# A two-layer gated cross-attention kernel: second attention by joined weights, two accumulator copies on VectorE, tile 0's row step one pair later

## The chip, the cores and the metric

The kernel runs on the 8 cores of one Trainium2 chip. Each core computes one batch element by itself; no data passes between cores. The time is device microseconds (us) of the slowest core. A core has a matrix engine (TensorE, PE in the views, with its weight loads as PEld), VectorE (DVE), ScalarE (ACT), GpSimd (POOL), and SyncE (SP), which here only issues transfers. Each engine runs its own instructions in program order and waits on semaphores for the others.

## The reference, cut to what matters

For each batch element x has 256 rows of 128, and the context ctx has 1601 rows of 128.

```python
x = x + tanh(g_xattn[0]) * L0_xattn(layernorm(x), ctx, ctx)      # 16 heads of 8
x = x + tanh(g_ffn[0])   * L0_ffn(layernorm(x))                  # router, top 2 of 8 experts, silu
x = x + tanh(g_xattn[1]) * L1_xattn(layernorm(x), ctx, ctx, side)
x = x + tanh(g_ffn[1])   * L1_ffn(layernorm(x))                  # gate, top 2 of 8 experts, gelu

def L1_xattn(q_in, k_in, v_in, side):                            # one head of 128
    Q = q_in @ Wq.T + bq
    K = k_in @ Wk.T + bk
    V = v_in @ Wv.T + bv
    att = Q @ K.T * 128 ** -0.5 + (beta_risk + beta_prio - beta_impl) * side
    return softmax(att) @ V
```

All experts are computed for all rows and weighted by their (mostly zero) weights.

## The kernel before, in words

**One list of steps.** `program()` (line 141) writes one list of steps, and each engine walks through the whole list and executes its own part of every step. So a step's place in the list fixes the order on every engine. TensorE's products go to PSUM buffers in rings: ring A (pA, three buffers of 512 columns, evacuated mostly by VectorE), ring B (pB, two of 1024, evacuated by ScalarE), ring C (pB again, as four halves, for the experts), and pO, the accumulator of attention outputs. TensorE waits for a ring's buffer to be free, the evacuating engine for it to be full.

**Opening.** Layernorm of x, queries and keys of layer 0 (`query0`, `keys0`), split in two fp16 halves and staged by DMA in stacked form (kst, qst). Values of layer 0 (`values 0 n`). Keys of layer 1 (`keys1`, four chunks: a product L695 and a copy with bias into k1T, L570) and values of layer 1 (`values 1 n`, four blocks of up to four context tiles: products L707, copies L583 on ring B or L1000 on ring A). Beside them run the row maxima of unit 0 (`maxima(0)`: products L741 and L749, maxima by VectorE L1027 and L1031, negated and put into mw by L1047 and L1048).

**Attention of layer 0.** There are 8 units (2 row tiles by 4 groups of heads), each with 13 context tiles in 7 pairs. `attention0` (line 99) writes for each pair: `s2` (transposed scores, products L772, exponential by ScalarE L601), further steps, the maxima of the next unit (L741, L1027), and `weigh` of the pair before (products L786 into pO). `put_max` adds the maxima to the queries (L756, L759, copy L586). After a unit's last pair, `keep_out` copies pO to oTs: by ScalarE (L594) for units 0 to 6, by VectorE (L1056) for unit 7. The next unit's first `weigh` waits for this copy. Two units are turned together (`turn_out`, L793), then `turn_attn` and `project`.

**Tile 0 ahead of time.** The table `FIRST_TILE` (line 91) puts steps of row tile 0 between the pairs of units 6 and 7: project, `norm` (statistics on VectorE, L958 to L963), `root` (reciprocal root on GpSimd, L477), `finish` (y on VectorE, L976), `turn` (TensorE L720, then y16hi, y16lo on VectorE, L991 and L992), `router` (L816, evacuated by L1094), `router_tanh` (L618), `silu` (L1099 to L1101, which round the router's hidden rows to r16), and two value blocks of layer 1.

**GpSimd.** After its staging it splits all expert weights into two fp16 halves (`split`, 12 blocks, three instructions each: L514, L516, L518). A block arrives by DMA from SyncE's queue, which issues the first one behind the staged keys of group 1. The blocks are spread evenly over the list's pairs; `root` of tile 0 stands behind 11 of them. Behind the last block GpSimd scales the side input (L540).

**Experts and second attention.** `silu_table` loads a table (L615). Each expert and row tile has four `up` chunks (L816, ring C), an activation by ScalarE (L610), `halve` (high half by GpSimd L531, low half by VectorE L1088) and `down` (L834, added up by VectorE L1112). Between them stand the steps of the second attention: `query1` (L728, then q1T on VectorE, L1133), `qk` (L858, products of q1T with k1T; VectorE adds the side input and takes maxima, L1139), `max1` (L1145), `exp1` (ScalarE L627), `turn_p`, `weigh1` and `out1` (L1163).

## Time and profile before

| | |
|---|---|
| three timed runs | 178.19, 185.01, 185.04 us; median 185.01 |
| profiled execution | 175.45 us |
| spans of its cores | 171.2 to 173.6 us; the page shows core 4, 173.6 us |
| PE busy | 159.0 us, 92% of the span |
| DVE busy | 140.5 us, 81% |
| ACT busy | 115.6 us, 67% |
| POOL busy | 118.0 us, 68% |
| chain that ended last, by engine | POOL 42%, PE 23%, DVE 16%, issue 11%, DMA 5% |

The share of busy time is an average over stages with different limits: the opening until about 26 us, the first attention until about 98 us, and the experts with the second attention from then on. Times in the rows are microseconds from the first instruction of that core. The chain that ended last is followed back from the last instruction, at each step to what released it. A row of the timeline merges neighbouring instructions of one kind; in brackets it has the idle time of the engine just before it, and what ended it.

### The profile page before, as it was taken

The page shows a single profiled execution, that of the slowest core. Times are in us where ns is not written, and L with a number is a line of the kernel's source. Part 1 is how long each engine was busy: PE and PEld are TensorE (multiplying, and loading weights), DVE is VectorE, ACT ScalarE, POOL GpSimd, SP SyncE. Part 2 cuts the span into 40 slices and gives each one's busy share as a digit, 9 for nine tenths or more (in the row PEclk, how much of TensorE's full clock was granted, in tenths as well). Part 3 has the DMA queues.
Part 4 walks back from the last instruction along what each step waited for, and adds up shares of the span by engine and source line. Part 5 has one row for each costly group of instructions (what it writes and reads, how often), then busy time and mean ns, then how long its engine had stood idle before and what let it go on. Part 6 is the DMA issues. An engine that isn't in the chain of part 4 may idle for free.

```text
span 173.6 us, 5546 instructions; the slowest of 8 cores (171.2 to 173.6 us)
## 1 busy us (share of the span) xinstructions
PE 159.0 (92%) x2240; PEld 107.8 (62%) x2240; DVE 140.5 (81%) x366; ACT 115.6 (67%) x251; POOL 118.0 (68%) x108
## 2 busy tenths in 40 slices
PE   7888989999999999999969987897999979979894
PEld 5454354545455545545536786895868569969893
DVE  4579978999999999999534589678977658896994
ACT  3172438898788878887865986487276179847750
POOL 8368069999999999999999084668611107457640
PEclk9999999999999999999987999999999999999999
DMA  5945799994463335300000000000000000000000
GB/s 77 259 117 131 174 342 316 314 315 156 164 181 88 101 123 185 115 11 0 4 0 4 0 4 0 4 0 4 2 4 2 0 0 4 0 4 0 6 13 21
DMA packets 5001, 14.09 MB, mean 81 GB/s; under 512 B 1024, under 2 KB 2288, under 8 KB 4976
## 3 DMA queue, kind: packets, MB, share of 16 engines
q1 hardware_dynamic: 4096, 12.67, 23.9%
q0 software_dynamic: 400, 0.77, 1.9%
q10 hardware_dynamic: 480, 0.30, 0.7%
q8 instruction: 18, 0.29, 0.7%
q14 instruction: 7, 0.06, 0.1%
HBM read 11.98 MB, written 0.13 MB: 70 GB/s over the span
## 4 chain that ended last, share of the span: by engine, by line
POOL 42%; PE 23%; DVE 16%; issue 11%; DMA 5%; SPq 1%; POOLq 0%; DVEq 0%
POOL w1lo L518 10%; POOL staging L516 9%; POOL w2lo L518 8%; PE pA L834 6%; POOL w1hi L514 5%; DVE probs L1088 5%; PE pB L816 4%; POOL w2hi L514 4%; DMA staging<-in_w_split 3%; POOL probs L531 3%; PE pO L786 2%; DVE acc L1112 2%; PE pO L877 2%; DMA xin<-in_x 2%; DVE y L976 1%
## 5 line engine op out<-in xcount | busy, mean ns | idle before, releaser
L601 ACT ACTIVATE probs<-pB 128x1024 f32<-128x1024 f32 (+1 forms) x56 | 53.8, 963 | 13.1 <-PE pB L772 12.4
L1027 DVE TENSOR_REDUCE mxp<-pA 128x1 f32<-128x512 f32 x96 | 59.3, 681 | 2.5 <-PE pA L741 1.6
L610 ACT ACTIVATE staging<-pB,rest 128x128 f32<-128x128 f32 x132 | 37.0, 377 | 14.4 <-PE pB L816 14.4
L531 POOL TENSOR_SCALAR probs<-staging 128x512 f16<-128x512 f32 x33 | 26.6, 813 | 15.5 <-ACT staging L610 14.9
L786 PE MATMUL pO<-probs,vst 128*9 128x128 f32 (+1 forms) x832 | 33.8, 278 | 0.6 <-ACT oTs L594 0.6
L834 PE MATMUL pA<-w2hi,probs 128*128 128x128 f16 (+1 forms) x264 | 26.8, 218 | 2.7 <-DVE probs L1088 1.5
L1088 DVE SCALAR_TENSOR_TENSOR probs<-staging,probs 128x512 f16<-128x512 f32 x33 | 24.1, 734 | 3.8 <-POOL probs L531 3.3
L741 PE MATMUL pA<-kst,qst 64*128 64x512 f16 x96 | 24.4, 380 | 1.1 <-DVE mxp L1027 0.6
L786 PEld LDWEIGHTS pO<-probs,vst 128*9 128x9 f32 (+1 forms) x832 | 17.2, 90 | 13.1 <-issue 4.7
L816 PE MATMUL pB<-y16hi,w1hi 128*128 128x128 f16 x132 | 23.8, 219 | 0.6 <-issue 0.6
L834 PEld LDWEIGHTS pA<-w2hi,probs 128*128 128x128 f16 x264 | 21.1, 98 | 4.9 <-issue 2.2
L816 PE MATMUL pB<-y16hi,w1lo 128*128 128x128 f16 x132 | 23.8, 219 | 0.0
L816 PE MATMUL pB<-y16lo,w1hi 128*128 128x128 f16 x132 | 23.8, 219 | 0.0
L834 PE MATMUL pA<-w2lo,probs 128*128 128x128 f16 (+1 forms) x132 | 23.4, 217 | 0.0
L772 PE MATMUL pB<-qmax,kst 64*128 64x256 f16 (+1 forms) x208 | 21.4, 279 | 0.3
L518 POOL TENSOR_TENSOR w1lo<-staging,w1hi 128x1536 f16<-128x1536 f32 (+1 forms) x6 | 17.7, 2946 | 0.5
L516 POOL TENSOR_SCALAR staging<-staging 128x1536 f32<-128x1536 f32 (+3 forms) x12 | 16.4, 1368 | 1.0
L518 POOL TENSOR_TENSOR w2lo<-staging,w2hi 128x1536 f16<-128x1536 f32 (+2 forms) x6 | 16.7, 2790 | 0.5
L772 PEld LDWEIGHTS pB<-qmax,kst 64*128 64x128 f16 (+1 forms) x208 | 6.4, 95 | 12.6 <-issue 9.1
L816 PEld LDWEIGHTS pB<-y16hi,w1hi 128*128 128x128 f16 x132 | 13.0, 98 | 1.6 <-issue 1.4
L741 PEld LDWEIGHTS pA<-kst,qst 64*128 64x128 f16 x96 | 7.3, 95 | 10.0 <-DVE mxp L1027 6.7
L816 PEld LDWEIGHTS pB<-y16lo,w1hi 128*128 128x128 f16 x132 | 12.9, 98 | 0.4 <-issue 0.3
(179 smaller groups left out, 257.0 us busy)
## 6 DMA issues: line engine op xcount, KB each, us to landing
staging<-in_w_split SPq DMA_DIRECT2D x9, 768.0 KB, 6.1
sc<-in_side SPq DMA_DIRECT2D x2, 800.5 KB, 14.0
ctxT<-in_ctxT SPq DMA_DIRECT2D x3, 256.0 KB, 6.0
kst<-khi SPq DMA_DIRECT2D x6, 100.1 KB, 5.2
staging<-in_w_split SPq DMA_DIRECT2D x1, 528.0 KB, 6.2
staging<-in_w_split SPq DMA_DIRECT2D x1, 516.0 KB, 3.8
staging<-in_w_split SPq DMA_DIRECT2D x1, 512.0 KB, 3.8
rest<-in_rest POOLq DMA_DIRECT2D x1, 429.5 KB, 5.2
```

Of the source, the lines that this page charges most:

```text
L516: pool.tensor_scalar(src, src, W_SCALE, 0.0, ALU.mult, ALU.add).then_inc(w_scaled, 1)
L518: pool.tensor_tensor(split_half(n, 1), src, split_half(n, 0), ALU.subtract).then_inc(lo_ready, 1)
L531: pool.tensor_scalar(hid16[k][0], hid[k], HID_SCALE[l], 0.0, ALU.mult, ALU.add).then_inc(hid_hi, 1)
L601: act.activation(halves[0], halves[1], ACT.Exp, scale=HD ** -0.5).then_inc(b_done, 1)
L610: last = act.activation(hid[(n - 1) % HIDS][:, cols], bank[:, cols], ACT.Silu if l == 0 else ACT.Gelu, scale=UNSCALE, bias=rb1[:, c:c + 1] ...
L741: mm(bank[:, 0:w], qst[rows, g, h % TWO, cols], kst[rows, g, c0:c0 + w], start=True, stop=True)\
L772: last = mm(banks[0:kr, o:o + TWO * PART], kst[rows, g, t * PART:t * PART + kr], qmax[i % 2][rows, :, :], start=True, stop=True)
L786: last = mm(pO[ROWS * h:ROWS * h + HD + 1, 0:PART], vst[0:kr, t, g * GH + h, :], probs[(i * PAIRS + p) % 3][0:kr, o:o + PART], start=(t == ...
L816: last = mm(bank[:, t * PART:(t + 1) * PART], w1_16[wh][:, c0:c0 + PART], y16[yh][:, r * PART:(r + 1) * PART], start=(n == 0), stop=(n == ...
L834: last = mm(bank[:, 0:n], h16[hh][:, c * PART:(c + 1) * PART], w2_16[wh][:, c0:c0 + n], start=((c, hh, wh) == terms[0]), stop=((c, hh, wh) ...
L1027: v.reduce_max(mxp[i % 2][:, h, c:c + 1], bank[:, 0:CHUNKS[c][1]], axis=AX.X).then_inc(a_done, 1)
L1088: v.scalar_tensor_tensor(hid16[k][1], hid[k], HID_SCALE[l], hid16[k][0], op0=ALU.mult, op1=ALU.subtract).then_inc(hid_lo, 1)
```

## The change

It has three parts.

1. **Second attention without keys.** Q K^T is (y Wq^T + bq)(ctx Wk^T + bk)^T. The changed kernel turns wq1 and wk1 (`turn_qk`), multiplies them once (`join_qk`: wqk of 128x128 and three columns for the biases), makes q1T with the joined weights and multiplies it with ctxT itself. A row's constant term (shift), which the softmax does not see except through the scaling of large numbers, is subtracted from and added to the negated maximum in one instruction. So `keys1` and k1T go; `query1` has a second product of one column and a second VectorE instruction, `max1` a second, dependent one. All value blocks of layer 1 are in the opening now, evacuated by ScalarE. Where the block (1, 1) stood ahead of the first `s2`, six warming products stand.
2. **Accumulators copied by VectorE.** `keep_out` of unit 6 goes from ScalarE to VectorE too.
3. **Tile 0's rows one pair later.** `finish` of tile 0 moves from pair 0 to pair 1 of unit 7, and so behind that copy in VectorE's order.

```diff
@@ FIRST_TILE
-              (UNITS - 1, 0): [('finish', 'm0', (0,))],
+              (UNITS - 1, 1): [('finish', 'm0', (0,))],
               (UNITS - 1, 2): [('turn', 'm0', (0,))],
               (UNITS - 1, 3): [('router', 0)],
-              (UNITS - 1, 4): [('router_tanh', 0), ('values', 1, 2)],
-              (UNITS - 1, 5): [('silu', 0), ('values', 1, 3)]}
+              (UNITS - 1, 4): [('router_tanh', 0), ],
+              (UNITS - 1, 5): [('silu', 0), ]}
@@ program
-    beside = {2: [("values", 0, 2), ("values", 0, 3)], 5: [("keys1", 0)], 8: [("keys1", 1)], 11: [("keys1", 2), ("keys1", 3)]}
+    beside = {2: [("values", 0, 2), ("values", 0, 3)], 4: [("turn_qk",)], 5: [("values", 1, 0)], 7: [("join_qk",)], 8: [("values", 1, 1)],
+              11: [("values", 1, 3)]}
...
-    steps += [("values", 1, 0)] + ahead[:2] + [("put_max", 0)] + ahead[2:] + [("values", 1, 1)]
+    steps += [("values", 1, 2)] + ahead[:2] + [("put_max", 0)] + ahead[2:] + [("warm", 6, 0)]
@@ scalar
-                    act.activation(k1T[:, c0:c0 + w], banks[:, 0:w], ACT.Identity, bias=bcol[:, 3:4]).then_inc(b_done, 1)
+                elif kind == "turn_qk":
+                    act.activation(qkT[:, :], banks[:, 0:2 * DIM], ACT.Identity).then_inc(b_done, 1)
+                elif kind == "join_qk":
+                    act.activation(wqk[:, :], banks[:, 0:DIM + 3], ACT.Identity).then_inc(b_done, 1)
...
-                elif kind == "keep_out" and a[0] < UNITS - 1:
+                elif kind == "keep_out" and a[0] < UNITS - 2:
@@ tensor
+                elif kind == "turn_qk":
                     pe.wait_ge(rest_in, 16)
-                    mm(banks[:, 0:w], wk1[:, :], ctxT[:, c0:c0 + w], start=True, stop=True).then_inc(b_full, 1)
+                    pe.wait_ge(second_in, 16)
+                    turn(banks[:, 0:DIM], wq1[:, :], ident[:, :])
+                    turn(banks[:, DIM:2 * DIM], wk1[:, :], ident[:, :]).then_inc(b_full, 1)
+                elif kind == "join_qk":
+
+                    pe.wait_ge(b_done, PLAN.unit(("turn_qk",)))
+                    wqT, wkT = qkT[:, 0:DIM], qkT[:, DIM:2 * DIM]
+                    mm(banks[:, 0:DIM], wqT, wkT, start=True, stop=True)
+                    mm(banks[:, DIM:DIM + 1], wkT, bcol[:, 2:3], start=True, stop=True)
+                    mm(banks[:, DIM + 1:DIM + 2], wqT, bcol[:, 3:4], start=True, stop=True)
+                    mm(banks[:, DIM + 2:DIM + 3], bcol[:, 2:3].broadcast_to([DIM, DIM]), bcol[:, 3:4], start=True, stop=True)\
+                        .then_inc(b_full, 1)
...
-                    mm(bank[:, 0:PART], wq1[:, :], yT[:, r * PART:(r + 1) * PART], start=True, stop=True).then_inc(a_full, 1)
+                    pe.wait_ge(b_done, PLAN.unit(("join_qk",)))
+                    rows = yT[:, r * PART:(r + 1) * PART]
+                    mm(bank[:, 0:PART], wqk[:, 0:DIM], rows, start=True, stop=True)
+                    mm(bank[:, PART:PART + 1], rows, wqk[:, DIM + 1:DIM + 2], start=True, stop=True).then_inc(a_full, 1)
...
-                    mm(bank[:, 0:w], q1T[:, k * PART:(k + 1) * PART], k1T[:, c0:c0 + w],
+                    mm(bank[:, 0:w], q1T[:, k * PART:(k + 1) * PART], ctxT[:, c0:c0 + w],
@@ vector
-                elif step == ("keep_out", UNITS - 1):
+                elif kind == "keep_out" and a[0] >= UNITS - 2:
...
-                    v.tensor_scalar(q1T[:, r * PART:(r + 1) * PART], bank[:, 0:PART], bcol[:, 2:3], DIM ** -0.5, ALU.add, ALU.mult).then_inc(a_done, 1)
+                    v.tensor_scalar(q1T[:, r * PART:(r + 1) * PART], bank[:, 0:PART], wqk[:, DIM:DIM + 1], DIM ** -0.5, ALU.add, ALU.mult)
+                    v.tensor_scalar(shift[:, r:r + 1], bank[:, PART:PART + 1], wqk[:, DIM + 2:DIM + 3], DIM ** -0.5, ALU.add, ALU.mult)\
+                        .then_inc(a_done, 1)
...
-                    v.tensor_reduce(nm1[:, k:k + 1], mx1[:, k, :], axis=AX.X, op=ALU.max, negate=True).then_inc(nm1_ready, 1)
+                    dve.wait_ge(a_done, PLAN.unit(("query1", k)))
+                    link(v.tensor_reduce(nm1[:, k:k + 1], mx1[:, k, :], axis=AX.X, op=ALU.max, negate=True))
+
+                    v.tensor_scalar(nm1[:, k:k + 1], nm1[:, k:k + 1], shift[:, k:k + 1], shift[:, k:k + 1],
+                                    ALU.subtract, ALU.add).then_inc(nm1_ready, 1)
```

What stands in the instruction order is shown at three places. First TensorE in the opening, from the last maxima of unit 0 to the first transposed scores. Before:

```order
L741 MATMUL pA<-kst,qst 128x512 x3
L695 MATMUL pB<-ctxT,rest 128x512
L695 MATMUL pB<-ctxT,rest 128x65
L749 MATMUL pA<-kst,qst 128x65 x4
L707 MATMUL pB<-rest,ctxT 128x128 x4
L741 MATMUL pA<-kst,qst 128x512 x2
L756 MATMUL pB<-qst,ident 128x256
L759 MATMUL pB<-ident,mw 128x128 x2
L741 MATMUL pA<-kst,qst 128x512 x3
L707 MATMUL pB<-rest,ctxT 128x128 x4
L772 MATMUL pB<-qmax,kst 128x256 x4
```

And in the changed kernel (L755 is what L741 was, L763 is L749, L718 is L707, L770 and L773 are L756 and L759, L786 is L772, L724 is the warming product):

```order
L755 MATMUL pA<-kst,qst 128x512 x3
L718 MATMUL pB<-rest,ctxT 65x128
L763 MATMUL pA<-kst,qst 128x65 x4
L718 MATMUL pB<-rest,ctxT 128x128 x4
L755 MATMUL pA<-kst,qst 128x512 x2
L770 MATMUL pB<-qst,ident 128x256
L773 MATMUL pB<-ident,mw 128x128 x2
L755 MATMUL pA<-kst,qst 128x512 x3
L724 MATMUL pO<-warm 128x256 x6
L786 MATMUL pB<-qmax,kst 128x256 x4
```

The two chunks of keys ahead of the last maxima have become one product of a value block; the value block behind the maxima is still there, and the one ahead of the first transposed scores has become six warming products.

Second, VectorE from the statistics of tile 0 to the copy of the last accumulator. Before:

```order
L963 TENSOR_SCALAR vpe<-mv 128x1
L976 TENSOR_SCALAR y<-xres,mv,rst 128x128
L991 TENSOR_SCALAR y16hi<-pA 128x128
L992 SCALAR_TENSOR_TENSOR y16lo<-pA,y16hi 128x128
L1094 TENSOR_SCALAR rz<-pA,rest 128x128 x4
L1000 COPY v<-pA 128x512
L1099 SCALAR_TENSOR_TENSOR rz<-rt,rz 128x512
L1100 TENSOR_SCALAR r16hi<-rz 128x512
L1101 SCALAR_TENSOR_TENSOR r16lo<-rz,r16hi 128x512
L1000 COPY v<-pA 65x128
L1056 COPY oTs<-pO 128x128
```

And in the changed kernel:

```order
L977 TENSOR_SCALAR vpe<-mv 128x1
L1066 COPY oTs<-pO 128x128
L990 TENSOR_SCALAR y<-xres,mv,rst 128x128
L1005 TENSOR_SCALAR y16hi<-pA 128x128
L1006 SCALAR_TENSOR_TENSOR y16lo<-pA,y16hi 128x128
L1104 TENSOR_SCALAR rz<-pA,rest 128x128 x4
L1109 SCALAR_TENSOR_TENSOR rz<-rt,rz 128x512
L1110 TENSOR_SCALAR r16hi<-rz 128x512
L1111 SCALAR_TENSOR_TENSOR r16lo<-rz,r16hi 128x512
L1066 COPY oTs<-pO 128x128
```

The copy of unit 6's accumulator has come in ahead of y, and the two copies of value blocks are gone.

Third, TensorE between the router and the first expert. Before:

```order
L786 MATMUL pO<-probs,vst 9x128 x8
L772 MATMUL pB<-qmax,kst 128x256 x4
L707 MATMUL pA<-rest,ctxT 128x128 x4
L786 MATMUL pO<-probs,vst 9x128 x8
L772 MATMUL pB<-qmax,kst 128x256 x4
L707 MATMUL pA<-rest,ctxT 65x128
L786 MATMUL pO<-probs,vst 9x128 x8
L772 MATMUL pB<-qmax,kst 65x256 x2
```

And in the changed kernel (L800 is what L786 was):

```order
L800 MATMUL pO<-probs,vst 9x128 x8
L786 MATMUL pB<-qmax,kst 128x256 x4
L800 MATMUL pO<-probs,vst 9x128 x8
L786 MATMUL pB<-qmax,kst 128x256 x4
L800 MATMUL pO<-probs,vst 9x128 x8
L786 MATMUL pB<-qmax,kst 65x256 x2
```

The two value blocks between the pairs are gone, nothing else moved.

## Rows read from the trace of the kernel before

**Rows 1.** The cores: span and mean granted TensorE clock.
```profile
core 2: 173.3 us, clock 1.000
core 4: 173.6 us, clock 0.990
```

**Rows 2.** Chain ending last, core 4 (start, length, what); then GpSimd's timeline, cores 4, 7.
```profile
16.93 6.06 DMA staging<-in_w_split
...
23.07 1.47 POOL L514 TENSOR_SCALAR w1hi<-staging 128x1536 f16<-128x1536 f32 x1 [6.27 <-DMA staging<-in_w_split]
...
21.93 1.47 POOL L514 TENSOR_SCALAR w1hi<-staging 128x1536 f16<-128x1536 f32 x1 [5.12 <-DMA staging<-in_w_split]
```

**Rows 3.** Timeline of core 4, VectorE at the end of the opening.
```profile
22.14 0.18 DVE L1047 TENSOR_REDUCE pA<-mxp 128x4 f32<-128x16 f32 x1
22.36 0.17 DVE L1048 TENSOR_SCALAR mw<-pA 128x4 f16<-128x4 f32 x1
23.54 3.08 DVE L1027 TENSOR_REDUCE mxp<-pA 128x1 f32<-128x512 f32 x5 [1.00 <-PE pA L741]
26.93 3.08 DVE L1027 TENSOR_REDUCE mxp<-pA 128x1 f32<-128x512 f32 x5 [0.32 <-PE pA L741]
```

**Rows 4.** Timeline of core 4 around tile 0's turn; the last row is core 6's.
```profile
87.41 0.62 PE L786 MATMUL pO<-probs,vst 128*9 128x128 f32 x16 [0.63 <-ACT oTs L594]
88.16 1.07 DVE L976 TENSOR_SCALAR y<-xres,mv,rst 128x128 f32<-128x128 f32 x1 [1.79 <-POOL rst L477]
89.37 0.30 PE L720 MATMUL pA<-second,y 128*128 128x128 f32 x1 [1.01 <-DVE y L976]
...
98.55 0.29 DVE L1056 COPY oTs<-pO 128x128 f32<-128x128 f32 x1 [0.97 <-PE pO L786]
...
89.81 0.30 PE L720 MATMUL pA<-second,y 128*128 128x128 f32 x1 [1.15 <-DVE y L976]
```

**Rows 5.** Timeline of core 1, from tile 0's turn to the table load.
```profile
89.75 0.30 PE L720 MATMUL pA<-second,y 128*128 128x128 f32 x1 [0.92 <-DVE y L976]
...
92.52 1.16 PE L707 MATMUL pA<-rest,ctxT 128*128 128x128 f32 x8
...
92.85 3.62 POOL L540 TENSOR_SCALAR sc<-sc,beta 128x1601 f32<-128x1601 f32 x2
93.55 0.62 ACT L618 ACTIVATE rt<-rz 128x512 f32<-128x512 f32 x1
...
94.60 1.74 ACT L601 ACTIVATE probs<-pB 128x1024 f32<-128x1024 f32 x2 [0.42 <-PE pB L772]
...
95.04 1.72 DVE L1100 TENSOR_SCALAR r16hi<-rz 128x512 f16<-128x512 f32 x1
...
96.36 1.28 ACT L615 ACT_TABLE_LOAD   x1
...
97.40 0.28 DVE L1000 COPY v<-pA 65x128 f32<-65x128 f32 x1
```

**Rows 6.** Core 4's timeline; then busy time and clock by stretch, cores 4 and 6.
```profile
96.22 0.43 DVE L1100 TENSOR_SCALAR r16hi<-rz 128x512 f16<-128x512 f32 x1
97.42 1.28 ACT L615 ACT_TABLE_LOAD   x1
...
core 4: us, PE busy (x) PEld busy (x) DVE busy (x) ACT busy (x) POOL busy (x), PEclk, DMA share, GB/s
90.00:93.00 3.00, 3.00 (x42) 1.78 (x32) 0.91 (x5) 1.02 (x1) 2.92 (x3) 0.50 0.02 5
...
90.00:93.00 3.00, 3.00 (x56) 2.00 (x56) 1.71 (x6) 1.34 (x2) 2.92 (x3) 1.00 0.02 5
```

**Rows 7.** Core 4, second attention: L728 (ns: min, median, max); VectorE and ScalarE, tile 1.
```profile
L728 PEld LDWEIGHTS pA<-yT,rest x4: 190/192/192, 122.6 to 135.2; 128*128 128x128 f32 x4
...
136.32 0.35 DVE L1163 SCALAR_TENSOR_TENSOR xres<-pO,rs,xres 128x128 f32<-128x128 f32 x1 [0.32 <-PE pO L877]
...
140.59 0.72 ACT L627 ACTIVATE sc<-sc,nm 128x512 f32<-128x512 f32 x1 [0.76 <-DVE nm L1145]
```

29 lines of the change are left out of this document (10 added, 19 removed).

## Prediction

> **What bounds the kernel now.** I read the view of the cores first. The two slowest are core 2 (173.3 us) and core 4 (173.6 us), and the granted clock of the one is 1.000, of the other 0.990 [rows 1]. The profiled execution took 175.45 us, 1.85 us more than the longest span. The median of the three timed runs is 185.01 us, 9.56 us above the profiled one, and one of them took 178.19 us. So all sums below are differences, made on the profiled execution and then added to 185.01.
>
> The chain that ended last on core 4 shows what holds the first 89 us. The first weight block is on its way from 16.93 for 6.06 us; from 23.07 GpSimd splits weights, eleven blocks one after another, and then makes the root (L477). VectorE is released by it and writes y (L976) at 88.16 [rows 2, 4]. TensorE runs the attention beside it and gets there first: it waits 0.63 us for ScalarE's copy of the accumulator (L594) and then 1.01 us for y before it can turn the rows of tile 0 (L720); on core 6 that second wait is 1.15 us [rows 4]. So at this point the attention has room and GpSimd has none. GpSimd's start is set by SyncE's queue and a DMA: it waited 6.27 us for the block on core 4, and 5.12 us on core 7, where it starts at 21.93 [rows 2].
>
> **The opening.** Four products of keys (L695), with their four copies by ScalarE, go; two transposes, four small products and two copies come, and three of the four value blocks of layer 1 run earlier. All this lies beside VectorE's maxima. What VectorE shows is two holes: 1.00 us after the maxima of unit 0 are split (L1048), waiting for a product of L741 that stands behind a value block and two key chunks in TensorE's order, and 0.32 us before 26.93, behind the second value block [rows 3]. The key chunks are gone after the change, one value block is left in the place of the first, and six short warming products stand where the second stood. If both holes close, the attention begins 1.32 us earlier. The lower end is 0: the first product of unit 1 also waits for the staged keys of group 1, and a DMA that lands as late as the product starts today would give nothing. I take 1.0, since the larger hole names TensorE as its releaser, not a DMA.
>
> **The accumulator of unit 6.** ScalarE copies it behind an exponential. VectorE has been idle for 1.79 us when it writes y at 88.16, so since 86.37, and needs 0.29 us for such a copy from PSUM (L1056) [rows 4]. TensorE's wait of 0.63 us can shrink by at most that; I take 0.5. For this the row step (finish) goes behind the copy on VectorE. The row step waited for GpSimd in any case and starts at the same instant, when the root is there, so the move costs nothing. Were that cover gone, it would cost one copy, 0.3 us.
>
> Neither gain reaches the end. TensorE still cannot turn tile 0 before y, and y cannot start before GpSimd's root. The wait of 1.01 us becomes 1.01 + 1.0 + 0.5 = 2.5 us. That is where the 1.5 us go.
>
> **After the turn.** Here GpSimd no longer holds TensorE. Value blocks (1, 2) and (1, 3) leave the stretch between router and first experts. On core 1, which has the full clock here, block (1, 2) starts at 92.52 and takes 1.16 us. It pushes back the later pairs, but what follows is held by ScalarE: its tanh of the router (L618) runs from 93.55 for 0.62 us, and the last two exponentials start at 94.60, after a wait of 0.42 us for TensorE. Without the value block they can start when the tanh ends, at 94.17. The table load at 96.36 and the experts behind it then move up by 94.60 - 94.17 = 0.43 us [rows 5]. VectorE's side gains less. Its rounding of the router's hidden rows (L1100) takes 1.72 us from 95.04 on, until 96.76, while GpSimd scales the side input until 96.47 (L540) [rows 5]; on core 4 the same instruction comes when GpSimd is done and takes 0.43 us [rows 6]. So by this row VectorE would not move up at all until 96.76, and saves only the copy of 0.28 us behind it. The Trainium skill ("SBUF — State Buffer", section "SBUF: two separate sides") says that VectorE and GpSimd share one pair of ports, taken for a whole instruction. By that rule the gain would be 0.28 us instead of 0.43, and the sum 0.15 us larger; the two rows of L1100 agree with it. I take 0.43, because the next thing that the experts wait for is ScalarE's table and activations, and keep 0.28 as the other end.
>
> **The second attention.** Four additions, all where the experts and the second attention share the engines. Two products of one column, each behind query1: one weight load of such a product is 0.19 us, so I bound each with one load and two, 0.19 and 0.38 us, and take 0.2, as next to nothing streams through and loads run ahead [rows 7]. Two instructions on VectorE behind max1: a reduction followed by a dependent instruction of 128x4 starts it 0.22 us later (22.14 to 22.36) [rows 3], so 0.22 each. For tile 1 the exponentials start only when the maximum is there: ScalarE waits 0.76 us for it, and the experts' activations stand behind them [rows 7]. For tile 0 VectorE has no pause behind the maximum. I count all four: 2 x 0.2 + 2 x 0.22 = 0.84 us. The two column results (shift) I count at nothing: for tile 1, VectorE then waits 0.32 us for TensorE (before L1163) [rows 7]. Without that cover they would cost at most 0.22 each. The products of queries with ctxT in place of k1T have the same shape and cost the same.
>
> **The clock.** Core 4 is the warning. After its two pauses (0.63 and 1.01 us) the granted clock was 0.50 from 90 to 93, that is 1.2 GHz instead of 2.4; core 6, with a wait for y of 1.15 us, kept 1.00 [rows 4, 6]. From the turn of tile 0 to the table load core 4 took 97.42 - 89.37 = 8.05 us and core 1 96.36 - 89.75 = 6.61 us: half the clock cost 1.44 us [rows 4 to 6]. With a pause of 2.5 us in one piece I expect this on most cores, so also on one of the late ones. Part of the slow stretch can fall into the pause itself and the value block is no longer in it, so the cost lies between 0 and 1.44 us; I take 1.0, nearer the measured end, since the slowest of several cores counts.
>
> **Sum.** Core 2 is the latest core at full clock: 173.3 - 0.43 + 0.84 + 1.0 = 174.7 us, against 173.6 of core 4 before. That is +1.1 us: 176.5 on the scale of the profiled execution, 186.1 on that of the median. In words: no difference of weight, a little on the slow side.
>
> **The rivals.**
> - Half clock on a late core, as above: 186.1 us, chance 0.50. Its own range is from +0.1 (no cost of the clock) to +2.2 (1.44 for the clock, 0.28 instead of 0.43, and 0.38 for each small product), so 185.1 to 187.2.
> - GpSimd holds the turn as before, but the clock falls on no late core: 173.3 - 0.43 + 0.84 = 173.7, so +0.1 and 185.1 us, chance 0.25. For it: core 6 kept its clock with a pause of the present size. Against it: the pause more than doubles.
> - The change does not do what it says in the opening, as group 1's keys land too late. The pause grows only by the 0.5 us of the copy; the end is held by GpSimd as before: again 185.1 us, chance 0.05.
> - The attention is not held by GpSimd, since the weights land earlier than in this profile, and the opening counts: -1.5 - 0.43 + 0.84 = -1.1, so 183.9 us, chance 0.12. For it: on core 7 the weights are there 1.14 us before core 4's. Against it: the wait for y is there on core 6 too, and a core that takes its weights earlier is not the slowest one.
> - Slower: the clock, once down, stays down through the first experts. Three microseconds at 0.50 cost 1.44, so 0.48 each; eight would cost 3.8, and 173.3 + 0.41 + 3.8 = 177.5 is +3.9, so 188.9 us, chance 0.08. It decides (2% is 3.7 us, and 0.1 are there without the clock) from 7.5 us of half clock on. Against it: core 4 met the same thing and lost 1.44 us in all before the table load, with a span only 0.3 us over core 2's.
>
> **How the numbers follow.** The likeliest is the first, 186.1 us. The chances of all cases inside 2% add up to 0.92; 2% is about what a measurement of this kernel can tell from no change. I leave 0.04 for an unseen gain of that size out of the fourth case and give slower the whole last case, less a little: 0.07. Executions of the same kernel lie between 175.45 and 185.04 us here, far wider than any term of the sum, and the changed kernel's median can fall anywhere in that. So the range starts at 175.0, the profiled time of before with half a microsecond of gain, and ends at 187.5, the top of the first case.
>
> **What would show it.** In the changed kernel's profile: GpSimd's first split starts within the spread of before, and its root at the same distance behind it; TensorE's wait for y grows to 2 to 3 us; VectorE's hole of 1.00 us in the opening is gone; the wait for the accumulator is under 0.3 us; from the turn to the table load a core with full clock takes about 6.2 us; clocks of several cores are under 1.00 around 90 us; the exponentials of tile 1 start about 0.4 us later against tile 0's experts. It would be wrong if the wait for y did not grow (the opening gave nothing), if no clock fell, or if the end of GpSimd's splits moved.

## The result, and the profile after

In 21 executions of each on one chip, taken alternately, the changed kernel had a median of 178.63 us and the kernel before 176.68 us. The ratio is 1.0127, 95% interval 1.0105 to 1.0148: about 2.2 us slower. Executions in which some cores run at a clock near 0.84 take about 185 us; they, and such cores, are left out of all ratios and readings here, and as two of the three executions ahead of the prediction were of that kind, 185.01 us is no scale for the change. The forecast was +1.1 us, called no difference of weight. The direction was right and the size was half. The largest part of the loss is one that the prediction did not have at all: GpSimd starts later.

The profiled execution took 179.03 us. First the view of the cores of the changed kernel, to set beside [rows 1]:

```profile
core 0: 177.2 us, clock 0.981
core 1: 171.9 us, clock 0.999
core 2: 177.0 us, clock 0.981
core 3: 172.7 us, clock 0.999
core 4: 174.0 us, clock 0.990
core 5: 173.3 us, clock 0.999
core 6: 176.8 us, clock 0.981
core 7: 171.8 us, clock 1.000
```

Cores 1 and 7 are 0.6 to 0.7 us above the fastest core of before (171.2 us); cores 0, 2 and 6 are 5 to 6 us above it, at a clock of 0.981. This is no chance of one execution: over all its executions an even core kept a clock of 0.995 or more in 12 of 80 cases, an odd one in 58 of 80. In the kernel before, as run beside the experiments, it was 200 and 208 of 264.

Where a late core loses shows GpSimd's first weight block, in the timelines of core 0 and core 7 of the changed kernel (compare [rows 2]):

```profile
25.76 1.47 POOL L514 TENSOR_SCALAR w1hi<-staging 128x1536 f16<-128x1536 f32 x1 [8.18 <-DMA staging<-in_w_split]
...
21.77 1.47 POOL L514 TENSOR_SCALAR w1hi<-staging 128x1536 f16<-128x1536 f32 x1 [4.89 <-DMA staging<-in_w_split]
```

The late start, 25.76 against 21.77 us, ends a wait for the DMA of the block, which was 8.18 us in place of 4.89. On cores 0, 2 and 6 GpSimd starts at 25.4 to 25.8 us; before, no core started after 23.93. GpSimd splits the blocks one after another, so root and y move with it. Core 0 around the turn of tile 0 (VectorE, then TensorE, then ScalarE; compare [rows 4]):

```profile
87.43 0.29 DVE L1066 COPY oTs<-pO 128x128 f32<-128x128 f32 x1 [0.16 <-PE pO L800]
90.86 1.07 DVE L990 TENSOR_SCALAR y<-xres,mv,rst 128x128 f32<-128x128 f32 x1 [3.13 <-POOL rst L477]
...
88.24 0.62 PE L800 MATMUL pO<-probs,vst 128*9 128x128 f32 x16 [0.55 <-ACT probs L602]
92.07 0.45 PE L731 MATMUL pA<-second,y 128*128 128x128 f32 x1 [2.89 <-DVE y L990]
...
99.93 1.28 ACT L616 ACT_TABLE_LOAD   x1
```

TensorE waits 2.89 us for y, in one piece. It still waits 0.55 us ahead of unit 7's first output product; only the releaser has changed, from the accumulator's copy to the exponential of that unit's first pair. What the clock does then shows in the busy time by stretch, core 0 (compare [rows 6]):

```profile
core 0: us, PE busy (x) PEld busy (x) DVE busy (x) ACT busy (x) POOL busy (x), PEclk, DMA share, GB/s
88.00:90.00 2.00, 0.95 (x20) 0.48 (x20) 0.00 (x0) 1.78 (x3) 2.00 (x1) 1.00 0.00 0
90.00:92.00 2.00, 0.00 (x0) 0.00 (x0) 1.07 (x1) 0.25 (x1) 1.92 (x4) 0.72 0.00 0
92.00:94.00 2.00, 1.93 (x22) 0.80 (x23) 0.58 (x2) 0.00 (x0) 1.92 (x2) 0.50 0.00 0
94.00:96.00 2.00, 2.00 (x30) 1.60 (x28) 0.54 (x3) 1.02 (x1) 2.00 (x2) 0.50 0.04 8
96.00:98.00 2.00, 2.00 (x32) 0.69 (x24) 0.59 (x3) 1.02 (x2) 2.00 (x2) 0.57 0.00 0
98.00:100.00 2.00, 1.50 (x38) 0.78 (x34) 1.38 (x3) 1.98 (x5) 0.35 (x1) 1.00 0.00 0
```

Granted 0.50 is 1.2 GHz in place of 2.4. It lasts some 6 us on core 0, twice as long as on core 4 before. From the turn to the table load core 0 takes 99.93 - 92.07 = 7.86 us, and core 7, at full clock, 94.29 - 88.46 = 5.83 us: 2.0 us for the clock. The rows of core 7 (compare [rows 5], where it was 6.61 us with the value blocks in between):

```profile
88.46 0.30 PE L731 MATMUL pA<-second,y 128*128 128x128 f32 x1
...
93.73 1.72 DVE L1110 TENSOR_SCALAR r16hi<-rz 128x512 f16<-128x512 f32 x1
94.29 1.28 ACT L616 ACT_TABLE_LOAD   x1
```

The length of the pause does not set the price. Core 4 waited 0.92 us for y and fell to half clock (7.30 us from turn to table load), core 5 waited 0.96 us and kept it (5.82 us).

The opening, finally, VectorE on core 0 (compare [rows 3]):

```profile
21.47 1.89 DVE L1036 TENSOR_REDUCE mxp<-pA 128x1 f32<-128x512 f32 x3 [0.72 <-PE pA L755]
...
24.75 6.15 DVE L1036 TENSOR_REDUCE mxp<-pA 128x1 f32<-128x512 f32 x10 [0.56 <-PE pA L755]
```

With one more of 0.18 us at 18.76, the holes add up to 1.46 us, where they were 1.32. From the first maximum to the first transposed scores it is 27.17 - 14.90 = 12.27 us; on core 4 before it was 26.29 - 14.12 = 12.17, and both numbers are the same within 0.02 us on all eight cores of their kernel. The holes moved ahead, to where value blocks and joined weights now stand among the maxima, and the attention begins no earlier.

### The profile page after: what moved, and what is told of

The parts are those of the page before. It is cut to its first block, busy times and chain, and to the rows that moved or that the text cites. A ratio compares the mean times of both kernels' runs of the same rounds, so it can differ in the third digit from the quotient of the medians.

```text
span 177.2 us, 5572 instructions; the slowest of 8 cores (171.8 to 177.2 us)
## 1 busy us (share of the span) xinstructions
PE 159.6 (90%) x2252; PEld 109.4 (62%) x2252; DVE 140.9 (80%) x369; ACT 114.8 (65%) x250; POOL 116.7 (66%) x108
## 3 DMA queue, kind: packets, MB, share of 16 engines
q1 hardware_dynamic: 4096, 12.67, 23.5%
## 4 chain that ended last, share of the span: by engine, by line
POOL 40%; PE 21%; DVE 13%; issue 10%; DMA 8%; ACT 6%; SPq 1%; ACTq 0%; DVEq 0%; POOLq 0%
POOL w1lo L518 10%; POOL staging L516 9%; POOL w2lo L518 8%; PE pA L848 6%; POOL w1hi L514 5%; DMA staging<-in_w_split 5%; PE pB L830 4%; POOL w2hi L514 4%; DVE probs L1098 4%; DMA second<-in_second 3%; POOL probs L531 2%; ACT staging L611 2%; PE pO L891 2%; PE pO L800 2%; DVE acc L1122 1%
## 5 line engine op out<-in xcount | busy, mean ns | idle before, releaser
L602 ACT ACTIVATE probs<-pB 128x1024 f32<-128x1024 f32 (+1 forms) x56 | 53.6, 963 | 17.6 <-PE pB L786 17.2
L531 POOL TENSOR_SCALAR probs<-staging 128x512 f16<-128x512 f32 x33 | 25.3, 773 | 17.0 <-ACT staging L611 16.5
L800 PE MATMUL pO<-probs,vst 128*9 128x128 f32 (+1 forms) x832 | 34.5, 282 | 1.1 <-ACT probs L602 1.1
L1098 DVE SCALAR_TENSOR_TENSOR probs<-staging,probs 128x512 f16<-128x512 f32 x33 | 24.9, 756 | 3.5 <-POOL probs L531 3.0
L800 PEld LDWEIGHTS pO<-probs,vst 128*9 128x9 f32 (+1 forms) x832 | 17.5, 91 | 14.2 <-issue 5.5
L755 PE MATMUL pA<-kst,qst 64*128 64x512 f16 x96 | 24.3, 381 | 1.2 <-DVE mxp L1036 0.9
L848 PE MATMUL pA<-w2lo,probs 128*128 128x128 f16 (+1 forms) x132 | 23.4, 217 | 0.0
L786 PE MATMUL pB<-qmax,kst 64*128 64x256 f16 (+1 forms) x208 | 21.6, 281 | 0.1
L786 PEld LDWEIGHTS pB<-qmax,kst 64*128 64x128 f16 (+1 forms) x208 | 6.4, 95 | 12.5 <-issue 9.5
L514 POOL TENSOR_SCALAR w1hi<-staging 128x1536 f16<-128x1536 f32 (+1 forms) x6 | 8.4, 1400 | 8.2 <-DMA staging<-in_w_split 8.2
```

Source lines behind the costliest of these rows:

```text
L514: pool.tensor_scalar(split_half(n, 0), src, W_SCALE, 0.0, ALU.mult, ALU.add).then_inc(w_scaled, 1)
L531: pool.tensor_scalar(hid16[k][0], hid[k], HID_SCALE[l], 0.0, ALU.mult, ALU.add).then_inc(hid_hi, 1)
L602: act.activation(halves[0], halves[1], ACT.Exp, scale=HD ** -0.5).then_inc(b_done, 1)
L786: last = mm(banks[0:kr, o:o + TWO * PART], kst[rows, g, t * PART:t * PART + kr], qmax[i % 2][rows, :, :], start=True, stop=True)
L800: last = mm(pO[ROWS * h:ROWS * h + HD + 1, 0:PART], vst[0:kr, t, g * GH + h, :], probs[(i * PAIRS + p) % 3][0:kr, o:o + PART], start=(t == ...
L848: last = mm(bank[:, 0:n], h16[hh][:, c * PART:(c + 1) * PART], w2_16[wh][:, c0:c0 + n], start=((c, hh, wh) == terms[0]), stop=((c, hh, wh) ...
```

## The experiments

**Which part costs.** My theory: the joined weights and the other two parts together lengthen the pause, and the clock does the rest. Rival: one part alone brings it.

j_only leaves `FIRST_TILE`'s `finish` at pair 0 and the copy of unit 6's accumulator on ScalarE, and has all of the joined weights. k_only is the kernel before with the other two edits alone:

```diff
-              (UNITS - 1, 0): [('finish', 'm0', (0,))],
+              (UNITS - 1, 1): [('finish', 'm0', (0,))],
...
-                elif step == ("keep_out", UNITS - 1):
+                elif kind == "keep_out" and a[0] >= UNITS - 2:
```

> The changed kernel with its second and third part undone: the accumulator of unit 6 is copied by ScalarE again and tile 0's row step (finish) is back at pair 0; the joined weights and the opening stay. Theory (the attention comes early, GpSimd's root does not, TensorE's wait for y grows and the clock falls to half on the late cores): the wait is about 0.5 us shorter than in the changed kernel (2.4 instead of 2.9 on a late core), and most of the slowdown stays, ratio to before 1.006 to 1.012. Rival (VectorE's accumulator copy and the later row step are what costs): ratio 1.000 to 1.003.

> The kernel before with the second and third part alone: VectorE copies the accumulator of unit 6, finish of tile 0 at pair 1; keys and values as before. Theory: TensorE's wait for the copy shrinks by 0.4 us and its wait for y grows by as much, so the ratio is 1.000 to 1.004, with a few more cores under clock 1.00. Rival (these parts cost): 1.008 or more.

j_only took 178.86 and 179.08 us, k_only 176.51 and 176.30 us, beside 176.04 to 177.92 us of the kernel before in the same session. These are two executions each, enough to tell the two kernels apart: the loss is in the joined weights and the opening that comes with them, and none of it shows in the other two parts. In j_only GpSimd starts at 25.37, 25.46 and 25.83 us on cores 0, 2 and 4; in k_only at most at 23.97. One expectation did not come true, that j_only's wait for y on the late cores is 0.5 us shorter than the 2.9 us of the changed kernel: it is 2.39, 3.15 and 3.26 us. Still the clock cost these cores only 1.4 us from turn to table load (7.2 to 7.3 us). With the copy on VectorE (k_only, core 4) TensorE's wait is this row:

```profile
87.42 0.63 PE L786 MATMUL pO<-probs,vst 128*9 128x128 f32 x16 [0.55 <-ACT probs L601]
```

0.63 us have become 0.55: the exponential was due 0.1 us ahead of the copy.

**What the pause costs.** busy_pause is the changed kernel with 24 warming products ahead of tile 0's turn, so that TensorE does not rest while it waits for y:

```diff
+                    if step == ("turn", "m0", (0,)):
+                        for _ in range(24):
+                            mm(bank[:, 0:BANK // 2], warm16[:, 0:PART], warm16[:, 0:BANK // 2], start=True, stop=True)
```

> The changed kernel with 24 warming products of 128x256 (2.6 us) on TensorE directly ahead of the turn of tile 0, into the bank that the turn overwrites: TensorE is busy where it waited. Theory: granted clocks return to 1.00 around the turn, and the slowest core loses only the net 0.4 us of small instructions: ratio 0.998 to 1.004. Rival one (the small instructions of the second attention cost the 2.2 us): ratio stays 1.010 to 1.015. Rival two (later weights cost it): ratio stays at 1.008 or more and GpSimd's first split starts later than 24 us on the slowest core.

177.18 and 177.12 us, with every core at full clock, beside 176.04 to 177.92 us of the kernel before: the ratio of about 1.00 that the theory had. Core 6 of this kernel is as late as any (GpSimd starts at 25.66, the turn is at 91.93). By stretch:

```profile
90.00:92.00 2.00, 1.53 (x15) 1.14 (x12) 1.07 (x1) 0.00 (x0) 1.92 (x4) 1.00 0.00 0
92.00:94.00 2.00, 2.00 (x41) 1.35 (x45) 0.63 (x3) 0.82 (x1) 1.92 (x2) 1.00 0.00 0
94.00:96.00 2.00, 1.76 (x44) 0.83 (x40) 1.08 (x4) 1.37 (x3) 2.00 (x2) 1.00 0.00 0
```

Turn to table load is 97.79 - 91.93 = 5.86 us, and the core's span 175.4 us against 176.8 to 177.2 of its like in the changed kernel. So the clock takes 1.4 to 1.8 us of a late core's span. It is one core of one profiled execution; the others of busy_pause had their block by 24.2 us. The products themselves (2.79 us on core 6) lift the cores that are on time from 171.8 to at least 174.0 us, so this is a measurement and no remedy.

**Is GpSimd the holder.** split_behind moves the eleventh weight block behind tile 0's root:

```diff
+        late = len(splits) - 2
+        mine = [x for x in mine if x != splits[late]]
...
-        steps += splits[...]
+        steps += ([splits[late]] if (i, p) == (UNITS - 2, 6) else []) + mine
```

> The changed kernel with GpSimd's 11th split block moved behind tile 0's root, so that the root waits for VectorE's variance and not for GpSimd's splits. Theory: TensorE's wait for y falls under 1 us on every core, the clock holds, and the earlier attention reaches the end: ratio 0.985 to 0.997, the last splits and the side scaling end about 4 us later than the table load. Rival (the small instructions cost it): ratio 1.000 to 1.010, since the attention's gain is real but the second attention gives it back.

All six executions (188.9 to 189.7 us) had cores near a clock of 0.84, so there is no time to compare; its other cores took 176.8 us or more, at a clock of 0.98 to 0.99, in place of the gain that was expected. GpSimd on core 5:

```profile
86.56 0.57 POOL L480 TENSOR_TENSOR rst<-vpe,neghalf 128x1 f32<-128x1 f32 x1 [6.51 <-DVE vpe L980]
...
98.56 3.18 POOL L543 TENSOR_SCALAR sc<-sc,beta 128x1601 f32<-128x1601 f32 x2
101.82 3.35 POOL L534 TENSOR_SCALAR probs<-staging 128x512 f16<-128x512 f32 x4
```

The root now waits 6.51 us for VectorE's statistics, so GpSimd no longer holds the turn, which comes at 88.81 after a wait of 0.41 us. But the block and the side input behind it keep GpSimd until 101.8, where the first experts' halves start. On core 7 of the changed kernel they start at 96.90. So this order only moved the hold; others were not tried.

**An earlier start.** weights_first is the changed kernel, with the first weight block asked for ahead of group 1's stack of keys; before_weights_first is the same edit on the kernel before:

```diff
+            load_split(0)
             sp.wait_ge(pads_rest, 1)
             for g in range(1, GROUPS):
...
-                load_split(g - 1)
+                if g < GROUPS - 1:
+                    load_split(g)
```

> The changed kernel, with the first block of expert weights asked for ahead of the stack of group 1's keys instead of behind it (three DMA issues of 0.6 us each), and blocks 1 and 2 one place earlier. Theory A (tile 0's turn waits for the root, which stands behind GpSimd's eleven weight blocks): GpSimd's first split starts about 1.5 us earlier on every core, PE's wait for y at the turn falls below 1.5 us on the late cores, no stretch at half clock, 176.0 to 177.0 us. Theory B (late cores are late by contention over the memory and not by the place in the queue): the first split lands as late as before the move, 178.5 us.

> The kernel before, with the first weight block asked for ahead of group 1's stack of keys, as in weights_first (which took 174.27 us on the changed kernel). If GpSimd's late start is all that the late cores have, all cores come to 171.2 to 172 us and the median to 173.6 to 174.0 us: 0.3 to 0.6 us below weights_first, since the changed kernel's own instructions cost a core that is not held 0.4 to 0.5 us net. Rival: before's copy of the accumulators by ScalarE and its 3-us earlier turn keep a clock loss, 175 to 176 us.

weights_first took 174.27 us (0.9926 of before, 0.9874 to 0.9978), more of a gain than the 176.0 to 177.0 us that theory A had. In its profiled execution all cores are between 171.7 and 172.2 us; the first splits start between 20.48 and 22.14 us, and TensorE waits for y on no core. before_weights_first took 174.53 us (0.9845, 0.9737 to 0.9953) where 173.6 to 174.0 were expected: 173.63 and 173.85 us, and twice 175.2 us, with one core at a clock of 0.99. So GpSimd's start is what the late cores of both kernels pay for, hold and clock together: moving it alone is worth 2.0% on the changed kernel (1.0127 to 0.9926) and 1.6% on the kernel before. With the early block in both, what is left between them is too small for these runs to tell; the intervals overlap.

**Why the block lands late.** Nothing in the change edits a DMA ahead of 25 us. Four theories, each with its kernel: the places of tiles in memory (k1T_kept), the joining's own steps (joins_too), the value blocks in the opening (values_back), and, found in the DMA view, TensorE's code.

> The changed kernel, with the tile k1T still allocated where it stood and qkT, wqk and shift at the end of memory, so that every tile has its address of before; no instruction differs. Theory A (the first weight block lands late on cores 0, 2 and 6, at 25.4 to 25.8 us instead of 22 to 24, by where tiles stand in memory): first splits start before 24.0 us on all cores, few cores with a clock of 0.99 or less, about 177 us. Theory B (it is the order or number of the opening's instructions, or the mere program): nothing changes, 178.5 us, three even cores with starts over 25 us.

k1T_kept (`k1T` allocated again, `qkT`, `wqk`, `shift` at the end) took 178.75 us, cores 2 and 6 starting at 25.60 and 25.10: it is not the places of the tiles.

> The kernel before, with the turning and joining of the second attention's weights added in the opening among unit 0's maxima, where the changed kernel has them, and their results not used; keys of the second attention are still computed. Theory A (the joined weights' own steps in the opening bring the late first weight blocks): starts over 25 us on even cores, about 178.5 us. Theory B (the removal of keys1, or the order of the value blocks): starts as before, at most 24.0 us, and a time within 0.5 us of before's, since ScalarE had room there.

joins_too adds `("turn_qk",)` and `("join_qk",)` to the slots 4 and 7 of the kernel before. 176.07 us, 0.9987 (0.9935 to 1.0039), starts at most 24.29: not the joining's steps by themselves.

> The changed kernel, with the last two value blocks of the second attention computed between the pairs of the last unit again (by VectorE, as before) and not in the opening. My theory: the opening ends no earlier (its stalls move), and the table load after the last exponential comes 0.3 to 0.4 us later on cores that are not held, so full-clock cores 172.0 instead of 171.7, late cores the same, 178.5 to 179 us. Rival (the value blocks in the opening cost VectorE's maxima time): attention begins 0.5 to 1 us earlier, the slowest cores the same since GpSimd holds them.

```diff
-              (UNITS - 1, 4): [('router_tanh', 0), ],
-              (UNITS - 1, 5): [('silu', 0), ]}
+              (UNITS - 1, 4): [('router_tanh', 0), ('values', 1, 2)],
+              (UNITS - 1, 5): [('silu', 0), ('values', 1, 3)]}
```

values_back took 178.38 us, with cores 0 and 6 starting at 25.32 and 25.14, so it is not these two blocks either. But my expectation for its other cores fell: none was at full clock, none below 173.3 us. Busy time by stretch at the end of the opening, core 7 of values_back, then core 1 of the changed kernel:

```profile
24.00:26.00 2.00, 1.67 (x4) 0.34 (x4) 2.00 (x4) 0.27 (x1) 1.92 (x2) 0.50 1.03 393
26.00:28.00 2.00, 2.00 (x12) 1.05 (x12) 1.04 (x2) 0.11 (x1) 2.00 (x2) 0.50 1.02 309
28.00:30.00 2.00, 2.00 (x19) 0.70 (x19) 1.69 (x3) 1.83 (x2) 1.92 (x2) 0.50 1.05 305
...
24.00:26.00 2.00, 1.40 (x8) 0.53 (x7) 1.93 (x4) 0.47 (x2) 1.92 (x2) 1.00 1.02 406
26.00:28.00 2.00, 1.71 (x18) 0.84 (x15) 2.00 (x4) 1.08 (x2) 2.00 (x1) 1.00 1.08 416
28.00:30.00 2.00, 2.00 (x42) 1.02 (x43) 2.00 (x4) 1.67 (x2) 1.92 (x3) 1.00 1.01 268
```

Without the blocks TensorE has 58 products between 14 and 26 us on core 1, with them 70 (51 in the kernel before), and the attention begins at half clock. From the first maximum to the first transposed scores it is 13.1 us on all eight cores of values_back, against 12.27: in this order the value blocks keep the clock up there.

What the kernels with late blocks have in common is a row of the DMA view that I had not looked at: an instruction packet of 16 KB on queue q8. In the kernel before, k_only and joins_too the first comes at 26 to 28 us, behind the first blocks; in the changed kernel, j_only, k1T_kept and values_back at 18 to 23.5 us, among them. Core 0 of the changed kernel, the DMA of the microsecond from 23:

```profile
q8 instruction: 1, 0.02, 6.0%
```

The kernel has 18 such packets, spread over the whole span, and 4504 of its 5572 instructions are TensorE's products and weight loads (2252 each). The Trainium skill ("Runtime: NRT & Kernel Launch", section "Instruction fetch mechanics") says that each sequencer refills its instruction memory through a DMA queue of its own, 256 instructions in a block of 16 KiB; the packet's 0.02 MB agrees, and so does the count, 4504 / 256 = 17.6. The same section calls the cost of such a fetch mostly hidden; by that the packets would cost next to nothing. The opening of the changed kernel has more products in it, so its stream runs out of a packet sooner. The test is to change only how many instructions do the same warming at the start:

```diff
-                    for _ in range(a[0]):
-                        mm(pO[:, a[1] * BANK // 2:(a[1] + 1) * BANK // 2], warm16[:, 0:PART], warm16[:, 0:BANK // 2], start=True, stop=True)
+                    wide = 2 if a[0] == 24 else 1
+                    for _ in range(a[0] // wide):
+                        mm(pO[:, 0:wide * BANK // 2], warm16[:, 0:PART], warm16[:, 0:wide * BANK // 2], start=True, stop=True)
```

That is fetch_later, 12 products of 512 columns for 24 of 256, on the changed kernel (its tile warm16 is twice as wide for it). fetch_ahead (on the changed kernel) has 96 of 64 columns; on the kernel before, fetch_earlier has 48 of 128, fetch_much_earlier 96 of 64, fetch_amid 64 of 96.

> The changed kernel, with the 24 warm products of 256 columns at its start replaced by 12 of 512 columns: the same TensorE time, 12 products fewer in TensorE's instruction stream. In before, the second-attention-free change and joins_too the first 16 KB instruction packet of queue q8 comes 26 to 27 us in, in every kernel with joined weights in use between 18 and 23 us, while the first weight blocks are on their way. Theory A (that packet belongs to TensorE's code and delays the blocks): with fewer instructions ahead of it the packet comes at 24 to 27 us, first splits start before 24.0 us on all cores, 176.5 to 177.5 us. Theory B (the packet's place does not follow TensorE's instructions, or does not matter): starts over 25 us remain on even cores, 178.5 us.

> The kernel before, with the 24 warm products of 256 columns replaced by 48 of 128 columns: the same TensorE time, 24 products more in its instruction stream. Theory A: the first q8 instruction packet comes at 18 to 23 us instead of 26, the first weight block lands after 25 us on two or three cores, their root waits for GpSimd until after 89.5 us, 178 to 179 us. Theory B: the packet stays or does not matter, starts at most 24.0 us, 176 to 177 us.

> The kernel before, with the 24 warm products of 256 columns replaced by 96 of 64 columns: 72 products more in TensorE's instruction stream. 24 more moved the q8 packet from 26 to 27 us to 22.5 to 25 us (fetch_earlier), so 72 more should bring it to 18 to 21 us. Theory A (the packet holds up the weight block that it falls into): on the later core of a pair the first split starts at 25 to 26 us, where it was 23.4 to 23.9 us before, and the time is 178 to 179 us. Theory B (the joined kernels' late blocks have another cause): starts at most 24.0 us, 176 to 177 us.

> The kernel before, with 64 warm products of 96 columns in place of 24 of 256 (the same columns): 40 products more in TensorE's stream. 24 more moved the q8 packet by about 3 us, 72 more to 10 us; 40 more should bring it to 18 to 22 us. Theory A (the packet holds up the weight block that it falls into): first split at 25 to 26 us on the later core of two or three pairs, a clock of 0.98 to 0.99 there, 178 to 179 us. Theory B (another cause): starts at most 24.3 us, 176 to 177 us.

> The changed kernel, with 96 warm products of 64 columns in place of 24 of 256: 72 products more, which brings the q8 packet to about 10 us, or ahead of it, and the next one to 25 to 30 us. Theory A: no first split after 24.3 us, 176 to 177 us, as with fetch_later (175.1 to 177.3 us), which moved the packet the other way. Theory B: three even cores over 25 us, 178.5 us.

Times of packets and splits are from one profiled execution each:

| kernel | first q8 packet, us | latest first split, us | ratio to before (95%) |
|---|---|---|---|
| changed kernel | 18.3 to 23.1 | 25.76 | 1.0127 (1.0105 to 1.0148) |
| fetch_later | 21.5 to 23.5 | 23.83 | 0.9999 (0.9941 to 1.0058) |
| fetch_ahead | 7.0 to 10.5 | 24.75 | 1.0005 (0.9967 to 1.0044) |
| before | 25.8 to 27.8 | 23.93 | 1 |
| fetch_earlier | 22.6 to 25.1 | 23.78 | 175.88, 176.17 us; before 176.4 (median) |
| fetch_amid | 14.8 to 17.1 | 25.42 | 1.0081 (1.0046 to 1.0116) |
| fetch_much_earlier | 7.0 to 10.0 | 24.23 | 1.0053 (0.9972 to 1.0134) |

In both kernels that move the packet on the changed kernel the loss is gone with every step of the change still in it. fetch_ahead takes it out of these transfers altogether; its one split after 24.3 us is on core 6, whose block is asked for at 19.03 us because its maxima start 2 us late. fetch_later moved it by less than was meant (24 to 27 us was expected), and on the later cores hardly at all, so how a packet at 23.4 us can spare the block is a question of its own; it is answered below. On the kernel before, 40 products more cost 0.8%. fetch_earlier and fetch_much_earlier did nothing that can be told, as theory A has it where the packet misses the transfers; both had been meant to hit them. fetch_amid did not hit the weight block itself but the key stacks ahead of it, and there one sees how. SyncE's issues of kst on core 4 of fetch_amid, then of the kernel before:

```profile
15.10 1.72 SPq L404 DMA_DIRECT2D kst<-khi  x1
...
18.15 0.59 SPq L410 DMA_DIRECT2D staging<-in_w_split  x1
...
15.02 0.59 SPq L404 DMA_DIRECT2D kst<-khi  x1
...
16.93 0.59 SPq L410 DMA_DIRECT2D staging<-in_w_split  x1
```

One issue takes 1.72 us instead of 0.59 right behind the packet (14.9 us on this core), and the weight block is asked for 1.2 us later. (In this profiled execution cores 4 to 7 also had mean clocks of 0.96 to 0.98; in the other nine no core is under 0.98, and they take as long.) This is the rule in these traces and not one core: of SyncE's issues of key stacks and weight blocks between 12 and 26 us on the 140 cores of the table below, 80 of the 136 that overlap a packet of q8 take over 0.8 us, and 32 of the 2323 others.

In the changed kernel it is something else. The block is asked for at 17.45 to 17.80 us on the late cores (16.6 to 17.9 before); from there to the first split it was at most 6.35 us and is now 7.6 to 8.1. That the core's transfers in general are slower would not explain it, for what is asked for behind the block lands ahead of it. The DMA view of core 0 of the changed kernel for the issues from 17.6 to 18.7 us, then of core 1 for those from 16.69 to 17.75 (KB, us from issue to landing):

```profile
staging<-in_w_split SPq DMA_DIRECT2D x1, 768.0 KB, 8.0
kst<-khi SPq DMA_DIRECT2D x1, 100.1 KB, 5.5
...
staging<-in_w_split SPq DMA_DIRECT2D x1, 768.0 KB, 5.2
kst<-khi SPq DMA_DIRECT2D x1, 100.1 KB, 4.4
```

On core 0 the two stacks issued next (at 18.26 and 18.77 us) land at 23.78 and 24.04 us, the block at 25.68; on core 1 they land at 21.69 and 21.98, the block at 21.86. Whether the block is late like this goes with the packet's place. Over 140 cores of the 18 profiles, by when the first packet of q8 ended, seen from the landing of the second stack:

| cores | packet ended | block landed over 0.7 us behind the second stack |
|---|---|---|
| even | 1.3 us ahead to 0.5 us behind | 19 of 21 (0.8 to 1.9 us) |
| even | at any other time | 0 of 49 (at most 0.5 us) |
| odd | 1.3 us ahead to 0.5 us behind | 2 of 24 (0.7 and 1.0 us) |
| odd | at any other time | 0 of 46 (at most 0.6 us) |

The two even cores that are spared in the first row are cores 2 and 6 of fetch_later, where the packet ended 0.4 us behind the stack; on cores 0, 2 and 6 of the changed kernel it ended between 0.2 us ahead and 0.1 us behind. So fetch_later differs from the changed kernel by half a microsecond, and that was enough; weights_first, with an earlier block, has the end of the packet 0.7 to 1.0 us behind the stack on its even cores. The table is a reading of traces made afterwards, with no run of its own; that the packet's place decides is what fetch_later and fetch_ahead tested. Where the Trainium skill has the fetch mostly hidden, these runs differ: it is hidden for TensorE (12.26 to 12.28 us from the first maximum to the first transposed scores in the changed kernel, fetch_later and fetch_ahead alike), and not for the block that GpSimd waits for.

Two things stay open. What in the chip lets one packet hold back the end of a transfer of 768 KB by up to 1.9 us was not tried apart. And why it strikes even cores and hardly an odd one was not found: of each two neighbours, in before too, one has its first block 1.0 to 1.9 us behind the other's (cores 6 and 7: 23.45 and 21.93), and with joined weights it is mostly the even one (25.39 and 21.77).

**What the shift costs.** no_shift is weights_first without the shift's product, its scaling and the second operation on the maximum:

```diff
-                    mm(bank[:, PART:PART + 1], rows, wqk[:, DIM + 1:DIM + 2], start=True, stop=True).then_inc(a_full, 1)
...
-                    v.tensor_scalar(shift[:, r:r + 1], ...)
...
-                    v.tensor_scalar(nm1[:, k:k + 1], nm1[:, k:k + 1], shift[:, k:k + 1], shift[:, k:k + 1],
-                                    ALU.subtract, ALU.add).then_inc(nm1_ready, 1)
```

> weights_first, with the second attention's shift left out: the shift's product on TensorE, its scaling on VectorE and the second operation on the maximum are gone for both tiles (the softmax is then not protected by the right maximum; that part of the computation is left out). My term for these six instructions was 0.84 us on the path (2 x 0.2 on TensorE and 2 x 0.22 on VectorE): undisturbed cores 171.0 to 171.3 instead of 171.9, and 173.4 us in all. Rival, since the stretch after the table load is 1.2 us longer than before's on undisturbed cores: the whole 1.2 us is theirs, cores at 170.7.

One clause of that text was wrong: the shift is subtracted and added back, so without it the maximum is the same up to rounding, and the softmax is as protected as before. no_shift took 173.29 us, 0.979 of before (0.9669 to 0.9911), with cores from 170.8 to 171.3 us against 171.7 to 172.2: 0.9 us for the six instructions. ScalarE's waits for the maxima, core 1, weights_first and then no_shift:

```profile
127.35 0.72 ACT L630 ACTIVATE sc<-sc,nm 128x512 f32<-128x512 f32 x1 [1.43 <-DVE nm L1162]
...
138.99 0.72 ACT L630 ACTIVATE sc<-sc,nm 128x512 f32<-128x512 f32 x1 [1.08 <-DVE nm L1162]
...
126.56 0.72 ACT L630 ACTIVATE sc<-sc,nm 128x512 f32<-128x512 f32 x1 [1.13 <-DVE nm L1156]
...
137.68 0.72 ACT L630 ACTIVATE sc<-sc,nm 128x512 f32<-128x512 f32 x1 [0.77 <-DVE nm L1156]
```

The second operation on the maximum costs 0.30 and 0.31 us where I had put 0.22. The joined weights without the shift and with the early weight block are ahead of both kernels so far; its three executions (173.1 to 173.4 us) lie below all four of before_weights_first in the same session (173.6 to 175.3 us).

> no_shift (173.29 us) with the 12 warm products of 512 columns in place of 24 of 256. With the first weight block already asked for early, GpSimd holds nothing on the late cores, so both theories expect no further gain: 173.0 to 173.4 us, cores at 170.7 to 171.3 us. If a core of the pair is still held by its first block, 0.2 us at most.

no_shift_fetch_later took 173.20 and 173.58 us, cores 170.9 to 171.8: nothing more to be had, as expected, since no core is held any longer.

## Why the prediction came out as it did

- **What bounds the kernel** (GpSimd's start holds tile 0's turn): right. weights_first, which moves that start alone, took the changed kernel from 1.0127 to 0.9926 of before, and split_behind freed the turn.
- **The weights land as before:** wrong, and this is the step that failed. I took it without a word, at 0 us, because no DMA is touched. GpSimd's start, 25.4 to 25.8 in place of at most 23.93 us, is worth 1.8 us on the slowest core.
- **The opening gives 1.0 us:** wrong. It took 0.1 us more (12.27 against 12.17 us). I summed up the holes that would close and did not ask what the blocks put in earlier would open. Nor did I see what the blocks do for the clock there (values_back).
- **The accumulator's copy gives 0.5 us:** wrong by size, 0.08 us. I bounded the gain by when VectorE is free, not by what else the products wait for: the first pair's exponential was next.
- **The pause grows to 2.5 us:** it grew to 2.4 to 2.9 us on the late cores, but not by those two gains, which were worth nothing together. The number came out by luck; what made the pause is GpSimd's start. On cores whose block was on time the wait for y is 0.96 us or less.
- **The clock costs 1.0 us:** the mechanism right, the size not. It was 2.0 us in the trace, and 1.4 to 1.8 us of a late core's span by busy_pause, since the half clock lasted 6 us and not 3. My reason for going below the measured 1.44 us, that part of the slow stretch would fall into the pause, did not hold.
- **0.43 us less from the value blocks, 0.84 us more in the second attention:** the net is about right, +0.41 forecast and +0.5 measured. From turn to end it is 82.85 us before (core 1), 83.34 in the changed kernel (core 7) and 82.40 in no_shift (core 1), all at full clock. So the six instructions cost 0.9 us, and the rest is 0.45 us shorter. The gain is larger at the table load (6.61 us from the turn before, 5.83 after, where I had 6.2; values_back, with the blocks back in their place, has 6.60 on core 1), but VectorE does not follow: its rounding ends 7.0 us behind the turn in both kernels (96.76 - 89.75 before, 95.45 - 88.46 after). This is what I had set as the other end by the rule of the ports ("SBUF — State Buffer" of the Trainium skill, section "SBUF: two separate sides"), and the rows agree with it: the rounding (L1110) takes 1.72 us on core 7 of the changed kernel, where GpSimd scales until 95.17, and 0.43 us on core 0, where GpSimd is done (compare [rows 5, 6]).
- **Sum.** For the slowest core I had -0.43 + 0.84 + 1.0 on the 173.3 us of core 2. Between that core and core 0 of the changed kernel (177.2 us) the traces have: the turn 1.8 us later (92.07 against 90.28), which I had at 0; from turn to table load 7.86 against 6.61 us, +1.25, where I had -0.43 + 1.0; behind it 77.3 against 76.4 us, +0.9, where I had 0.84. In sum 3.9 us. Core 4, the slowest before, is 0.3 us above core 2. The profiled execution of before is one of its faster ones (175.45 us against a median of 176.68), so the ratio over all executions gives 2.2 us and not the 3.6 of the two profiled ones.
- **The range.** The top of the first case, +2.2, should have been +2.1 by its own terms (173.3 - 0.28 + 1.20 + 1.44 = 175.66, less 173.6).

That the direction came out right is in part luck as well: the forecast had a clock loss behind a pause that its own gains would make, and the runs have that loss behind a pause that a late DMA makes, plus the delay itself.

Of my signs, that GpSimd's first split starts within the spread of before failed, and I had named what that would mean ("if the end of GpSimd's splits moved"). The hole of 1.00 us in the opening is gone, but others are there in its place; TensorE no longer waits for the accumulator ahead of unit 7's first output product, but still 0.55 us, for an exponential; from turn to table load it is 5.8 and not 6.2 us. Clocks under 1.00 around 90 us, and a wait for y of 2 to 3 us on the late cores, came true.

## What to carry to other kernels

Before you count a change as touching no transfer, look at when each engine's instruction packets come: more instructions early in a long stream can move a packet to the end of a transfer that something waits for, which cost about 2 us here and was mended by merging a dozen of them. A gain that ends ahead of a wait for another engine is spent in that wait, and if TensorE is the one that waits, the clock can charge it again. When work is put into holes, lay out the new order against the waits; the sum of the old holes is not the gain.
